# First attention: the value products and the late products change places in TensorE's order

## The edit

In every step in which a unit has values to multiply, `values` now comes ahead of `late_turn` in TensorE's order. No instruction is added or removed, and the orders of the other engines are as they were. Steps 2 and 5 have no late products, so nothing changes in them.

```diff
             def unit(g, b, before, this):
                 for st in range(STEPS):
                     late = this if st >= 3 else before
                     if late:
                         transposes(g, b, st, before)
                     early_turn(g, b, st, before, this)
                     if this:
                         scores(g, b, st, before)
-                    late_turn(g, b, st, before, this)
                     if late:
                         values(g, b, st, before)
+                    late_turn(g, b, st, before, this)
```

## The program it belongs to

```python
x = layernorm(x + L0_attention(x))        # the change acts here
x = layernorm(x + L0_ffn(x))              # weights by a 16-entry table
x = layernorm(x + L1_attention(x))
x = layernorm(x + L1_ffn(x))              # ternary weights

def L0_attention(x, W_qkv, W_out, s):     # B=4, L=512, D=512, 8 groups of 4 query heads, HD=64
    q, k, v = split(x @ W_qkv)
    q, k = rope(q), rope(k)
    attn = where(window_of_128, -inf, q @ k.T / 8)
    w = softmax(concat([attn, s]))[..., :-1]   # a sink beside the keys
    return (w @ v) @ W_out
```

## Baseline

| what | value |
|---|---|
| time, median of 3 runs | 2965.78 us (2965.76 to 2974.72) |
| the profiled execution | 2970.48 us, span 2968.4 us |
| mean granted clock of TensorE | 0.955 |
| TensorE matmul busy | 2592.2 us, 87% of the span |
| VectorE busy | 2112.1 us, 71% |
| ScalarE busy | 1617.6 us, 54% |
| GpSimd busy | 1150.6 us, 39% |

### One profiled run, no edit

One profiled execution on the slowest core, in us unless ns is written; L12 is line 12 of the kernel. 1 busy time (PEld: TensorE's weight loads), 2 busy tenths in 40 slices (PEclk: granted clock), 3 DMA queues, 4 the chain that ended last, 5 costly groups with the idle time before them and its releaser, 6 DMA issues. The chain is left out here.

```text
span 2968.4 us, 43391 instructions
## 1 busy us (share of the span) xinstructions
PE 2592.2 (87%) x12524; PEld 1963.8 (66%) x12524; DVE 2112.1 (71%) x3802; ACT 1617.6 (54%) x3761; POOL 1150.6 (39%) x993
## 2 busy tenths in 40 slices
PE   4899989989898999989945999993999999699998
PEld 3677667667666666666734777772667767588886
DVE  2888888888888888888855776765676676335534
ACT  2776666766676676666733333222676676443331
POOL 2666666666665665656610000000000000154443
PEclk9999999999999999999977999996999999799999
DMA  3212222222221212212222111112000000110000
GB/s 102 65 47 57 59 55 54 54 58 51 55 58 48 68 47 55 58 50 59 52 78 78 47 46 42 45 48 106 1 1 1 0 1 1 33 53 15 5 9 29
DMA packets 91836, 132.91 MB, mean 45 GB/s; under 512 B 11744, under 2 KB 49120, under 8 KB 90720
## 3 DMA queue, kind: packets, MB, share of 16 engines
q1 hardware_dynamic: 91616, 130.29, 15.9%
HBM read 59.86 MB, written 19.01 MB: 27 GB/s over the span
## 5 line engine op out<-in xcount | busy, mean ns | idle before, releaser
L816 DVE TENSOR_TENSOR b_pT_lo<-T,b_pT_hi 128x512 fp32r<-128x512 f32 x512 | 328.7, 681 | 59.6 <-ACT b_pT_hi L689 57.6
L765 DVE TENSOR_REDUCE b_mx<-S 128x2 f32<-128x1024 f32 x256 | 311.4, 1216 | 74.6 <-PE S L433 74.6
L658 ACT ACTIVATE b_probs<-S,b_nm 128x512 f32<-128x512 f32 x512 | 350.6, 699 | 0.0
L447 PE MATMUL T<-ident,b_probs 128*128 128x128 f32 x2048 | 273.1, 277 | 36.2 <-ACT b_probs L658 19.5
L447 PEld LDWEIGHTS T<-ident,b_probs 128*128 128x128 f32 x2048 | 241.2, 143 | 82.5 <-issue 46.3
L689 ACT CAST b_pT_hi<-T 128x512 fp32r<-128x512 f32 x512 | 274.4, 587 | 34.7 <-PE T L447 28.8
L464 PE MATMUL O<-b_pT_hi,b_v 128*128 128x512 f32 x512 | 222.3, 434 | 28.1 <-DVE b_pT_lo L816 28.1
L499 POOL TENSOR_TENSOR b_rope_x<-b_rope_x,b_cos 128x512 f32<-128x512 f32 (+1 forms) x98 | 159.4, 1626 | 208.6 <-DVE b_rope_s L797 208.5
L464 PE MATMUL O<-b_pT_lo,b_v 128*128 128x512 f32 x512 | 203.3, 397 | 0.0
L1507 POOL TENSOR_TENSOR e_o_lo<-e_o,e_o_hi 128x512 fp32r<-128x512 f32 x16 | 20.5, 1280 | 423.0 <-ACT e_o_hi L1570 423.0
L327 PE MATMUL M<-xT_hi,b_wq_hi 128*128 128x512 f32 x392 | 167.7, 428 | 18.0 <-POOL b_wq_lo L542 11.6
(11 more groups left out here) (231 smaller groups left out, 7549.7 us busy)
## 6 DMA issues: line engine op xcount, KB each, us to landing
b_qs<-b_rope_h SPq DMA_DIRECT2D x130, 128.0 KB, 2.3
b_qs<-b_rope_l SPq DMA_DIRECT2D x130, 128.0 KB, 2.3
d_q_raw<-in_w_ternary SPq DMA_DIRECT2D x96, 128.0 KB, 2.1
b_idx<-in_idx SPq DMA_DIRECT2D x33, 260.0 KB, 2.7
b_kh<-b_rope_h SPq DMA_DIRECT2D x66, 128.0 KB, 2.3
b_kl<-b_rope_l SPq DMA_DIRECT2D x66, 128.0 KB, 2.3
w<-b_wsel SPq DMA_DIRECT2D x32, 260.0 KB, 2.1
c_raw<-w SPq DMA_DIRECT2D x13, 640.0 KB, 3.9
```

The lines of the kernel that those rows point to most:

```text
L447: last = nc.tensor.transpose(s.T[:, i, P * t:P * (t + 1)], probs[:, head % 2, t, P * kt:P * (kt + 1)], s.ident[:])
L658: last = nc.scalar.activation(probs[:, h % 2, t, :], s.S[:, 2 * ((st - 1) % 2) + i, :], ACT.Exp, bias=nm[:, h % 2, t:t + 1], scale=SCALE, ...
L765: nc.vector.reduce_max(mx[:, st % 2, :], s.S[:, 2 * (st % 2):2 * (st % 2) + 2, :], AX.X).then_inc(mx_done, 1)
L816: nc.vector.tensor_tensor(pT[1][:, i, :], s.T[:, i, :], pT[0][:, i, :].bitcast(F32), ALU.subtract).then_inc(t_lo, 1)
```

## Measured

Run time went up by 1.4%.

| | before | after |
|---|---|---|
| time, median | 2970.25 us (4 runs, 2965.76 to 2978.59) | 3013.01 us (4 runs, 3011.49 to 3014.66) |
| ratio | | 1.0141, 95% interval 1.0113 to 1.0168 |
| span of the profiled execution | 2968.4 us | 3012.5 us |
| mean granted clock of TensorE | 0.955 | 0.956 |
| TensorE matmul busy, 800 to 1200 us | 366.04 us | 358.48 us |

The kernel is slower by 42.8 us. The loss is in the first attention: a unit takes 1.39 us more, and thirty times that is 42 us. The granted clock is the same, the instructions are the same, and both busy engines are less busy in a stretch of the same length. So nearly all of the time went into waiting.

A forecast was written before the change was run, and what follows sets the result against it. It took TensorE together with a chain through ScalarE, VectorE and GpSimd to set the first attention's pace; gains and losses summed to about +0.3 us a unit, times thirty, +9 us: 2975 us, 8 times in 10 between 2952 and 2998.

The forecast's parts named there:

- The sum of +0.3 us a unit: All gains and losses of a first-attention unit together: about +0.3 us, times thirty units, +9 us.
- Gains of 1.0 us (step 3): In step 3 value products put first mostly fit into TensorE's 2.34 us wait for the value split, gaining 1.0 us.
- about 0.9 us (steps 6 and 7): Value products fill step 6's 0.67 us wait for the residual sum; little moves in step 7; about 0.9 us together.
- losses of 1.3, 0.6 and 0.8 us (steps 1, 4 and 5): The gains of steps 3, 6 and 7 are given back in steps 1, 4 and 5: 1.3, 0.6 and 0.8 us.
- the forecast's term for step 1: Of the time given back in a unit, 1.3 us falls in step 1.
- The first attention sets the pace and thirty units multiply the change: TensorE and a ScalarE, VectorE, GpSimd chain set the first attention's pace; a unit's change counts about thirty times.
- The wait for the value split in step 3: TensorE stands 2.34 us before step 3's spread transposes; the four products, 0.93 us, mostly fit into that wait.
- the one for the residual sum in step 6: TensorE's 0.67 us wait for the residual sum in step 6 is filled by value products.
- The copy in step 4 would be 0.4 us late: ScalarE's copy of M in step 4, at 1031.83 before, starts near 1032.3, ahead of step 5's casts.
- The loss shows as lost cover, in step 4 too: Step 4's six late projections, moved behind the values, no longer cover the wait for pT_lo; step 4 loses 0.6 us.
- Copies behind the values close a longer loop: The copies of M, now behind the value products, close a longer loop; no separate size given.

## Looking back

### Why the prediction had the direction and missed the size

The forecast was 2975 us, 9 us above the 2965.78 us of before, with a range up to 2998 us. Measured were 3013.01 us, 42.8 us above a before of 2970.25 us. In short, a unit has eight steps. In each of them VectorE makes `pT_lo`, the low halves that the value products read. In steps 0 and 4 TensorE also makes a projection in the PSUM bank M, in two halves. The first half may start when VectorE's normalise has read M. After the second, late half ScalarE copies M, and VectorE's row swap waits for that copy.

The main cause of the loss is one that the forecast named, with too small a delay: with the value products ahead of the late half, ScalarE's copy of M starts 0.9 us later in steps 0 and 4 of each unit. Swapping the order in these two steps alone made the kernel 58.6 us slower, and swapping it in all the others alone made it 22.5 us faster. The sum of the two, +36.1 us, comes near the whole change's +42.8; the 6.7 us between them are within the intervals of the three runs.

Three steps of the forecast failed: its addition, the gains that it set against the loss, and the size of the copy's delay.

- **The sum of +0.3 us a unit.** It doesn't follow from its own terms. Gains of 1.0 us (step 3) and about 0.9 us (steps 6 and 7), and losses of 1.3, 0.6 and 0.8 us (steps 1, 4 and 5), make +0.8 us a unit, 24 us in thirty units, or 2990 us. The forecast's 9 us thus lacks 15 us by addition alone. The rest lies in the terms: gains of 1.9 us a unit were forecast, and swapping every step but 0 and 4 gave 0.75 (22.5 us in thirty units); losses of 2.7 us were forecast, and swapping steps 0 and 4 alone cost 1.95 (58.6 us). So the gains were far too large, and the losses too large as well, which hid part of it. The comparison is rough, because the forecast's term for step 1 also holds that step's own swap.
- **The first attention sets the pace and thirty units multiply the change.** Right. A unit grew by 1.39 us, thirty of them by 42 us.
- **The wait for the value split in step 3, and the one for the residual sum in step 6, go.** Right as waits: both left TensorE's list. Wrong as gains of 1.0 us and about 0.9 us, which were booked against the losses. The next projection writes the same bank M that normalise reads, and normalise came 2.2 us behind the value split in VectorE's queue before and after. From the split to the projection it took 2.92 us before and 2.93 us after. With steps 3 and 7 swapped alone, which puts the values ahead of the spread transposes, the kernel was only 13 us faster, 0.4 us a unit, while TensorE waited 24.5 us for normalise. With steps 1 and 6 swapped alone it couldn't be told from before, and the wait for the residual sum stood one step later. The 2.34 us that the forecast took for the wait in step 3 is also that of the longest units only: 45.5 us in thirty units is 1.5 us each.
- **The copy in step 4 would be 0.4 us late.** The delay is mis-sized. The forecast let TensorE reach the values 1.0 us sooner, so that only `pT_lo` held them up and part of their 0.9 us was covered. The projection's start is tied to normalise, so nothing came off. The copy came 5.89 us behind normalise in place of 4.99 us: 0.90 us late, and the same 0.9 in step 0, where the forecast named the delay but gave it no size. With step 4 alone swapped the kernel lost 28.0 us, with half the value products moved in both steps 21.6 us.
- **The loss shows as lost cover, in step 4 too.** Only in part. In step 4 the value products ran at once behind the scores, because `pT_lo` was ready; the same with steps 0 and 4 alone swapped, where TensorE hardly waited for normalise (0.2 us in all). The longer waits for `pT_lo`, 1.17 us in step 5 for 0.54 us before, come behind the late copy: the row swap waits for the copy, and `pT_lo` stands behind the swap in VectorE's queue. VectorE's idle time ahead of the row swap rose by 55.2 us.
- **Copies behind the values close a longer loop.** Right, and the larger part of the matter. The runs show that a delay of the copy is paid: 0.46 us twice in a unit cost 21.6 us, 0.9 us once 28.0 us. The way round the loop is read from the traces: normalise, first half, scores, values, late half, copy, row swap, VectorE's queue, normalise.
- **A tempting other reading: the new 38.8 us wait of projections for normalise is the loss.** It nearly equals the 42.8 us, and isn't the cause: without steps 0 and 4 the wait is 37.8 us and the kernel faster than before; with steps 0 and 4 alone it is 0.2 us and the kernel the slowest of all.

The Trainium skill ("Perfetto Trace Analysis", section "Matmuls") says that independent matmul groups should rotate through different PSUM banks, so that the evacuation of one overlaps the next group's products. The trace agrees in so far as it shows what one shared bank does: the first half of the projection in step 4 waits 0.93 us until normalise has read M. More banks for M weren't tried here.

Two things stay open. One is which part of the other steps' gain of 22.5 us each step has: steps 3 and 7 gave 13.0 us, steps 1 and 6 4.6 us, with an interval that includes no difference at all. The other is the way from the late copy to the next unit. GpSimd, too, waits longer for the row swap, 241.9 us in place of 178.6 from 150 to 1560 us, and no run separated the way through VectorE's queue from the one through GpSimd. ScalarE's wait for GpSimd's products didn't grow, though (105.4 us before, 103.4 after), which speaks for VectorE's queue.

### What to carry to other kernels

A product placed late in a step isn't only cover for a wait: ask who reads its result next, and whether that reader stands at the head of another engine's queue. Put work whose result is copied out and feeds that queue first, and let work whose result can wait fill in behind it. Before booking a wait that a new order removes as a gain, follow the freed engine to its next dependency; when the release there comes from another engine's queue at the same distance as before, most of the gain becomes a wait with another name. Add the terms up once more before the forecast is written down. And a new wait about as large as the loss isn't its cause until a run with that wait and without the loss has been looked for.

### What the runs showed that had not been expected

The order of before was not the best of those run: with the swap in steps 1, 3, 6 and 7 alone the kernel took 2949.56 us, 22.5 us less than before, although TensorE then waits 37.8 us for normalise. And 0.9 us of delay in one copy of a unit was paid in full, as far as the interval tells (28.0 us in thirty units, 0.93 us each), though ScalarE is busy for only 277 of 400 us in that stretch and stood idle for 1.08 us ahead of the copy: being idle on average didn't make the copy's place in the loop any looser.
